# Running maxima of the edge phase in chunks of 128 edges on 128 partitions

## What was changed

The turned logits stand on 128 partitions (visit, head, chunk) with 128 edges each instead of 16 partitions with 1024, so that one transpose each way takes the place of eight. The running maxima go forward and backward inside each chunk; then the ends of the chunks are turned to a row, two short scans run over the chunks, their results are turned back, and two joins give each chunk what came before and after it. The table of penalties is built in the node phase with 448 columns per chunk, stored, and loaded once per visit on 64 partitions. The order of logits, exponentials and messages inside their tiles changes from (chunk, visit, head) to (visit, head, chunk). In the diff P = 128, C = 8, H = 8.

```diff
@@ -42,6 +42,12 @@
 SUMS = H * HW + H
 EDGE = P + C * T + 2 * C
 K = V // 2
+JHC = 2 * H * C
+Q = 32
+TB = 3 * P + 2 * Q
+TP = P
+TR = 2 * C
+TN = TR * P
 SLOTS = 4
 GSLOTS = 7
...
@@ -168,10 +173,9 @@
         sb, ps, sem = kit.sb, kit.ps, kit.sem
 
         with ExitStack() as early:
-            starts, d_lin, dp_lin = (
-                early.enter_context(nc.sbuf_tensor(n, [P, EL], I32)) for n in ("starts", "d_lin", "dp_lin"))
-            d16 = early.enter_context(nc.sbuf_tensor("d16", [P, EL], U16))
-            pen = early.enter_context(nc.sbuf_tensor("pen", [P, EL], BF16))
+            d_ext = early.enter_context(nc.sbuf_tensor("d_ext", [TP, TN + 2], I32))
+            d16 = early.enter_context(nc.sbuf_tensor("d16", [TP, TN], U16))
+            tabs = early.enter_context(nc.sbuf_tensor("tabs", [TP, TR, TB], BF16))
             gcol, gcol_t, gcol_n = (early.enter_context(nc.sbuf_tensor(n, [P, 2], I32)) for n in ("gcol", "gcol_t", "gcol_n"))
             gcol_b = early.enter_context(nc.sbuf_tensor("gcol_b", [P, 2], F32))
             grow_n = early.enter_context(nc.sbuf_tensor("grow_n", [1, G - 1], I32))
...
@@ -330,10 +334,9 @@
                 load_xT(c)
                 load_x(c)
             sp.wait_ge(derived, 1)
-            sp.dma_start(scr["dst16"].rearrange("(p n) -> p n", p=P), d16[:, :]).then_inc(stored, 16)
+            sp.dma_start(scr["dst16"].rearrange("(p n) -> p n", p=TP), d16[:, :]).then_inc(stored, 16)
             sp.wait_ge(derived, 2)
-            sp.dma_start(scr["pen"][0:EP].rearrange("(p n) -> p n", p=P), pen[:, :]).then_inc(stored, 16)
-            sp.dma_start(scr["pen"][EP:EP + 1].rearrange("(p n) -> p n", p=1), pen[0:1, 0:1]).then_inc(stored, 16)
+            sp.dma_start(scr["tabs"].rearrange("(p g) c n -> p (g c) n", g=2), tabs[:, :, :]).then_inc(stored, 16)
             sp.wait_ge(visits_ok, 1)
             sp.dma_start(scr["visit_tile_f"].rearrange("(a n) -> a n", a=1), tile_f[:, :]).then_inc(stored, 16)
 
...
@@ -530,15 +533,43 @@
                     dve.tensor_scalar(passed[0:n, c, :], vrow_f[0:n, :], gcol_b[0:n, c:c + 1], None,
                                       ALU.is_ge).then_inc(passed_ok, 1)
 
+            own = d_ext[:, 1:TN + 1].rearrange("p (r n) -> p r n", n=P)
+            NEXT, BACK, CUM, START, CUMB = 3 * P, 3 * P + Q, slice(0, P), slice(P, 2 * P), slice(2 * P, 3 * P)
+
             def short_dst():
-                dve.tensor_copy(d16[:, :], d_lin[:, :]).then_inc(derived, 1)
+                dve.tensor_copy(d16[:, :], d_ext[:, 1:TN + 1]).then_inc(derived, 1)
 
             def run_starts():
-                dve.tensor_tensor(starts[:, :], d_lin[:, :], dp_lin[:, :], ALU.not_equal).then_inc(step, 1)
+                dve.tensor_tensor(tabs[:, :, START], own, d_ext[:, 0:TN].rearrange("p (r n) -> p r n", n=P),
+                                  ALU.not_equal).then_inc(tabled, 1)
+
+            def apart_before():
+
+                dve.tensor_tensor(tabs[:, :, CUM], own, d_ext[:, 0:TN:P].unsqueeze(2).broadcast_to([TP, TR, P]),
+                                  ALU.not_equal).then_inc(tabled, 1)
+                dve.wait_ge(tabled, 2)
+                dve.memset(tabs[:, 0:TR:C, CUM], 1.0).then_inc(tabled, 1)
+
+            def apart_after():
+
+                dve.tensor_tensor(tabs[:, :, CUMB], own, d_ext[:, P + 1:TN + 2:P].unsqueeze(2).broadcast_to([TP, TR, P]),
+                                  ALU.not_equal).then_inc(tabled, 1)
+                dve.wait_ge(tabled, 4)
+                dve.memset(tabs[:, C - 1:TR:C, CUMB], 1.0).then_inc(tabled, 1)
+
+            def chunk_rows():
+
+                dve.wait_ge(tabled, 5)
+                for g in range(2):
+                    rows = slice(g * C, g * C + C)
+                    for to, of in ((NEXT, P - 1), (BACK, 2 * P)):
+                        dve.tensor_copy(tabs[:, rows, to:to + Q].rearrange("p c (a n) -> p c a n", n=C),
+                                        tabs[:, rows, of].unsqueeze(1).unsqueeze(1).broadcast_to([TP, C, Q // C, C])) \
+                            .then_inc(tabled, 1)
 
             def penalties():
-                dve.wait_ge(step, 8)
-                dve.tensor_scalar(pen[:, :], starts[:, :], NEG, None, ALU.mult).then_inc(derived, 1)
+                dve.wait_ge(tabled, 9)
+                dve.tensor_scalar(tabs[:, :, :], tabs[:, :, :], NEG, None, ALU.mult).then_inc(derived, 1)
 
             def visit_rows():
 
...
@@ -884,8 +920,8 @@
                 sp.dma_start(edge[:, s, j, :], io["edge"][row_of(g), :, :].rearrange("a p c -> (a p) c")).then_inc(in_[s], 16)
                 sp.dma_start(d16r[:, s, j, :], scr["dst16"].rearrange("(g n) -> g n", n=GE)[row_of(g), :]
                              .broadcast_to([P, GE])).then_inc(in_[s], 16)
-                sp.dma_start(penr[H * j:H * j + H, s, :], scr["pen"][row_of(g * GE, GE + 1)].rearrange("(a n) -> a n", a=1)
-                             .broadcast_to([H, GE + 1])).then_inc(in_[s], 16)
+                sp.dma_start(tabr[C * H * j:C * H * (j + 1), s, :],
+                             scr["tabs"][row_of(g), :, :].broadcast_to([H, C, TB])).then_inc(in_[s], 16)
                 sp.dma_start(er3[:, s, j, :], scr["er"][:, row_of(t), :].rearrange("p a c -> p (a c)")).then_inc(in_[s], 16)
 
...
@@ -1150,19 +1187,38 @@
                 m4 = msg[:, b, 0:n, 0:H * HW].rearrange("p c (h w) -> p c h w", w=HW)
                 dve.tensor_tensor(m4[:, :, :, 0:DH],
                                   gat[:, row_of(at), 0:n, 0:D].rearrange("p a c (h d) -> p (a c) h d", h=H),
-                                  ps_p.rearrange("p (c j h) -> p c j h", j=2, h=H)[:, 0:n, j, :].unsqueeze(3)
+                                  ps_p.rearrange("p (j h c) -> p j c h", j=2, h=H)[:, j, 0:n, :].unsqueeze(3)
                                   .broadcast_to([P, n, H, DH]),
                                   ALU.mult).then_inc(msg_ok, 1)
 
+            BACK_SCANNED, ENDS_TURNED, CARRIES_SCANNED, CARRIES_TURNED, JOINED_BEFORE = 1, 3, 5, 6, 7
+
             def scans(k, s):
+                crossed = k * JOINED_BEFORE
                 dve.wait_ge(eT_ps, k + 1)
-                dve.tensor_tensor_scan(ps_e[0:2 * H, 0:GE], penr[:, s, 0:GE], ps_e[0:2 * H, 0:GE], NEG,
+                dve.tensor_tensor_scan(ps_e[:, 1, :], tabr[:, s, P:2 * P], ps_e[:, 0, :], NEG,
                                        ALU.add, ALU.max).then_inc(runf_ok, 1)
+                dve.wait_ge(runf_ok, k + 1)
+                dve.tensor_tensor_scan(ps_e[:, 2, ::-1], tabr[:, s, 2 * P:P:-1], ps_e[:, 1, ::-1], NEG,
+                                       ALU.add, ALU.max).then_inc(crossing, 1)
+                dve.wait_ge(crossing, crossed + BACK_SCANNED)
+                for i, at in enumerate((0, P - Q)):
+                    dve.transpose(edges_of[:, i * Q:i * Q + Q], ps_e[:, 2, at:at + Q]).then_inc(crossing, 1)
+                dve.wait_ge(crossing, crossed + ENDS_TURNED)
+                dve.tensor_tensor_scan(carry[:, 1:Q], tabr[:, s, 3 * P:3 * P + Q - 1], edges_of[:, Q:2 * Q - 1], NEG,
+                                       ALU.add, ALU.max).then_inc(crossing, 1)
+                dve.tensor_tensor_scan(carry[:, 2 * Q - 2:Q - 1:-1], tabr[:, s, TB - 1:TB - Q:-1], edges_of[:, Q - 1:0:-1],
+                                       NEG, ALU.add, ALU.max).then_inc(crossing, 1)
+                dve.wait_ge(crossing, crossed + CARRIES_SCANNED)
+                dve.transpose(carried[:, :], carry[:, :]).then_inc(crossing, 1)
+                dve.wait_ge(crossing, crossed + CARRIES_TURNED)
+                dve.scalar_tensor_tensor(ps_e[:, 3, :], tabr[:, s, 0:P], carried[:, Q - 1:Q], ps_e[:, 2, :],
+                                         ALU.add, ALU.max).then_inc(crossing, 1)
                 if not known(k, 1):
                     dve.wait_ge(m_ps, k)
-                dve.wait_ge(runf_ok, k + 1)
-                dve.tensor_tensor_scan(runm[:, ::-1], penr[:, s, GE:0:-1], ps_e[0:2 * H, GE - 1::-1], NEG,
-                                       ALU.add, ALU.max).then_inc(runm_ok, 1)
+                dve.wait_ge(crossing, crossed + JOINED_BEFORE)
+                dve.scalar_tensor_tensor(runm[:, :], tabr[:, s, 2 * P:3 * P], carried[:, Q:Q + 1], ps_e[:, 3, :],
+                                         ALU.add, ALU.max).then_inc(runm_ok, 1)
 
...
@@ -1314,10 +1370,8 @@
             def turn_logits(k, s):
                 pe.wait_ge(e_ok, k + 1)
                 if not known(k, 1):
-                    pe.wait_ge(runm_ok, k)
-                for c in range(C):
-                    last = pe.transpose(ps_e[0:2 * H, c * P:(c + 1) * P], e[:, c * 2 * H:(c + 1) * 2 * H], ident[:, :])
-                last.then_inc(eT_ps, 1)
+                    pe.wait_ge(runf_ok, k)
+                pe.transpose(ps_e[:, 0, :], e[:, :], ident[:, :]).then_inc(eT_ps, 1)
 
             def turn_maxima(k, s):
                 pe.wait_ge(runm_ok, k + 1)
@@ -1325,10 +1379,7 @@
                     pe.wait_ge(mend_ok, k)
```

(59 more changed lines are left out.)

## The program it belongs to

```python
feat_src = (feat @ W_n).reshape(N, H, D)                       # H = 8, D = 32
el = jnp.einsum('nhd,hdt->nht', feat_src, attn_l)              # er, em alike
e = (left + right + em_e) / 3.0                                # [E, H], from el[src], er[dst], em
e = jnp.where(e > 0, e, NEG_SLOPE * e)
e_max = jax.ops.segment_max(e, dst, num_segments=N)
e_exp = jnp.exp(e - e_max[dst])
e_sum = jax.ops.segment_sum(e_exp, dst, num_segments=N)
msg = feat_src[src] * (e_exp / e_sum[dst])[:, :, None]
rst = jax.ops.segment_sum(msg, dst, num_segments=N)
```

## Where the time went without the edit

| | |
|---|---|
| median of three executions | 3124.01 us (3116.37 to 3127.91) |
| profiled execution, time and span | 3127.9 us, 3126.0 us |
| busy in the span: TensorE, VectorE | 2864.9 us (92%), 2634.9 us (84%) |
| busy in the span: ScalarE, GpSimd | 1699.5 us (54%), 1614.5 us (52%) |
| first gather of the edge phase | 363.9 us |
| end of the last gather of the edge phase | 2171.3 us |
| busy in 1000 to 1500 us: TensorE, VectorE | 464.11 us, 469.26 us |
| busy in 1000 to 1500 us: ScalarE, GpSimd | 321.55 us, 379.88 us |
| granted TensorE clock in 1000 to 1500 us | 0.99 |

### One profiled run, no edit

How to read it: one execution, slowest core, us unless ns; L and a number is a source line. 1 busy time by engine, 2 the same in 40 slices (tenths; PEclk the granted TensorE clock), 3 DMA queues, 4 the chain that set the end, 5 groups by cost and what they waited for, 6 DMA issues and landing times. The chain is left out here.

```text
span 3126.0 us, 74943 instructions
## 1 busy us (share of the span) xinstructions
PE 2864.9 (92%) x21342; PEld 2372.5 (76%) x21343; DVE 2634.9 (84%) x4799; ACT 1699.5 (54%) x5754; POOL 1614.5 (52%) x1721
## 2 busy tenths in 40 slices
PE   8996599998999999999999999999499999999999
PEld 6565477777777777777777777777388888888899
DVE  5676699998999998899999999999687777777776
ACT  6552256665666666666666666666443333333343
POOL 3777677777777777777777777775000000000000
PEclk9998799999999999999999999999699999999999
DMA  8678867776677767676767767775210000000000
GB/s 317 214 252 301 308 199 209 201 207 197 203 217 208 204 206 199 199 211 200 210 200 200 209 200 216 205 209 151 85 55 22 21 22 21 22 21 18 18 23 11
DMA packets 275739, 499.69 MB, mean 160 GB/s; under 512 B 80615, under 2 KB 177410, under 8 KB 268816
## 3 DMA queue, kind: packets, MB, share of 16 engines
q0 software_dynamic: 85264, 282.10, 31.1%
q1 hardware_dynamic: 190336, 215.88, 21.5%
HBM read 410.22 MB, written 87.57 MB: 159 GB/s over the span
## 5 line engine op out<-in xcount | busy, mean ns | idle before, releaser
L946 POOL DMA_INDIRECT gat<-scratch_table,idx x1356 | 1307.3, 964 | 419.1 <-issue 409.1
L1344 PE MATMUL ps_s<-msg,oh 128*128 128x272 f32 x3992 | 1023.6, 405 | 105.9 <-ACT tmp L1015 56.0
L1344 PEld LDWEIGHTS ps_s<-msg,oh 128*128 128x128 f32 x3992 | 738.5, 192 | 253.8 <-ACT tmp L1015 106.7
L1024 ACT ACTIVATE acc<-acc,sc 128x33 f32<-128x33 f32 x2000 | 458.8, 340 | 221.0 <-DVE acc L1138 219.3
L1635 ACT ACTIVATE h<-ps_h,fsh,fsc 128x512 f32<-128x512 f32 (+1 forms) x416 | 291.1, 751 | 507.8 <-PE ps_h L1849 507.8
L1151 DVE TENSOR_TENSOR msg<-gat,ps_m 128x2048 f32<-128x2048 f32 x250 | 558.7, 2276 | 0.5 <-ACT ps_m L1030 0.5
L1588 POOL DMA_DIRECT2D out<-y x13 | 9.9, 758 | 896.7 <-DVE y L1803 896.7
L1015 ACT ACTIVATE tmp<-ps_s,sc 128x33 f32<-128x33 f32 x2000 | 386.7, 305 | 17.2
L1004 ACT CAST oh<-ps_o 128x1024 f32<-128x1024 bf16 x250 | 259.3, 1037 | 141.5 <-PE ps_o L1281 131.4
L1678 DVE CAST h_hi<-h 128x1024 fp32r<-128x1024 f32 (+1 forms) x208 | 137.3, 660 | 200.7 <-ACT h L1635 200.5
L1164 DVE TENSOR_TENSOR_SCAN runm<-penr,ps_e 16x1024 f32<-16x1024 bf16 x125 | 284.3, 2274 | 12.8
(11 more groups left out here) (222 smaller groups left out, 5133.0 us busy)
## 6 DMA issues: line engine op xcount, KB each, us to landing
d16r<-scratch_dst SPq DMA_DIRECT2D x250, 256.0 KB
scratch_acc<-acc SPq DMA_DIRECT2D x250, 136.0 KB
scratch_ahead<-stage SPq DMA_DIRECT2D x26, 1152.0 KB, 5.1
gat<-scratch_ahead POOLq DMA_DIRECT2D x26, 1152.0 KB
edge<-in_edge SPq DMA_DIRECT2D x250, 88.0 KB
gat<-scratch_table,idx POOLq DMA_INDIRECT x1356
scratch_table<-stage POOLq DMA_DIRECT2D x49, 144.0 KB, 5.2
xq<-in_xT SPq DMA_DIRECT2D x7, 896.0 KB, 10.5
```

The lines of the kernel that those rows point to most:

```text
L946: pool.indirect_dma_start(out=gat[:, s, c, :], out_offset=None, in_=scr["table_rows"], in_offset=bass.IndirectOffsetOnAxis(ap=rows[:, at:a ...
L1024: act.mul(acc[:, new, cols], acc[:, old, cols], sc[:, j, 0, h:h + 1]).then_inc(scaled, 1)
L1344: last = pe.matmul(ps_s[j][:, 0:SUMS], oh[:, s, j, c, :], msg[:, 2 * (s % 2) + j, c, :], start=(c == 0), stop=(c == n - 1), skip_group_che ...
```

## Measured

Change in run time: +0.35%.

The changed kernel takes 3135.54 us (median of 7 executions, 3134.52 to 3144.64) and the kernel before, on the same chip, 3125.64 us (7 executions). The ratio is 1.0035 with a 95% interval of 1.002 to 1.0051: slower by a third of a per cent, though VectorE is busy 2384.0 us instead of 2634.9 and TensorE 2732.3 instead of 2864.9.

A forecast was written before the change was run, and what follows sets the result against it. The prediction took GpSimd's end-to-end gathers to bound the edge phase, with VectorE waiting for them. About 5 us won back after the last gather, against 2 us lost in the node phase, led to 3120 us, range 3104 to 3134.

The forecast's parts named there:

- 2 us lost in the node phase: Node phase: building the 448-column table adds some 10 us of VectorE work, of which 2 us lie on the path.
- 5 us won back at the end of the edge phase: After the last gather: two pairs of shorter scans and turns on VectorE give back about 5 us.
- gathers set the pace of the edge phase: Edge phase: GpSimd issues gathers end to end, 14.5 us a pair; VectorE's saving does not shorten them.
- VectorE saves about 1.5 us a step: Edge phase: VectorE saves roughly 1.5 us a pair, 180 us in all, through shorter scans.
- The way to the other side: Node phase delayed in full by table work and store, gathers slowed by 1%: 10 plus 17 minus 5 us, 3146 us.
- A loss of over 0.5%: Whole kernel: the outcome of being slower by over 0.5%, chance 0.12.

## Review

### Why the prediction was wrong

The prediction was no measurable change, 3120 us with a range of 3104 to 3134. The kernel took 3135.54 us, 0.35% more than before. The main cause is the new table of penalties. With the table neither made nor stored nor loaded, and the chunked maxima kept, the kernel took 1.0006 times the time before (0.9997 to 1.0015); with the new node phase, which makes and stores the table, in front of the old edge phase, 1.0024 times (1.0015 to 1.0032), so 0.24 of the 0.35% come with the node phase alone. The prediction had two terms wrong, 2 us lost in the node phase and 5 us won back at the end of the edge phase. With the 7.7 and 0 us that the profiles show, its sum from 3124 would have been 3131.7 us.

*That gathers set the pace of the edge phase, and that VectorE's saving there is worth nothing, held.* GpSimd issued gathers for 892.0 of 900 us after the change, as before. With half the gathers left out, one execution of each kernel, the changed one was 31 us faster (3046.96 against 3078.12 us) in spite of its later start, and with all gathers nothing of this shows.

*That the node phase has some 10 us more VectorE work, of which 2 us lie on the path, failed in its second half.* The work was sized well: 11.9 us of passes against 3.8 before. Of the 8.1 us more, most was on the path: the first gather into the staging tile started 6.5 us later and the edge phase 7.7. Over all profiles the edge phase started at 369.85 to 371.54 us in the four kernels that make the whole table, and at 363.37 and 363.87 in the two with the old node phase, 6.0 to 8.2 us later. The passes stand between the statistics of the tiles; ScalarE waits for these, up to 2.25 us at a time, and TensorE for ScalarE. TensorE was busy 32.00 of 32.0 us between 30 and 62 us before, and 26.46 after; with four passes taken out it was back at 32.00, and the edge phase began at 366.59 us instead of 371.54. VectorE's busy share, 25.33 of 32 us before, looked like room for 6.7 us, but it could not be used: a pass of 2.27 us and the statistics of two tiles behind it, 1.33 us, make 3.6 us for two tiles, and TensorE needs 2.16 us for two. The tiles measured ahead had run out by 43 us, where TensorE first stood idle, and it could not make up what it lost, as it was busy for all of the 18 us from 62 to 80 us, before and after the change. A start that slips in this phase is carried on, because the staging gathers and then the edge gathers follow end to end: from the first staging gather to the edge phase it took 284.6 to 287.7 us in all eight profiles.

*That 5 us come back after the last gather failed.* That stretch took 43.4 us before and 43.5 after. Counted from VectorE's first scan there to the feed-forward phase, 1.5 us came back (45.1 us instead of 46.7), but VectorE stood 1.6 us further behind the last gather than before. The scans did get shorter, but the turned maxima and the turned logits wait in TensorE's order behind segment sums: VectorE waited 2.00 us for the one (1.56 before) and 2.57 us for the other (2.22 before). The segment sum ahead of the turned logits took 6.62 us instead of 5.51, as TensorE was granted 0.50 of its clock for 5.4 us of it instead of 3.1.

*That VectorE saves about 1.5 us a step was too much.* Its own terms, 4.55 us of scans against 2.1 of new work and 1.2 of waits, give 1.25. The chain of maxima fell by more, by 2.0 us, from 4.64 to 2.65; but 1.36 us of idle time stood right behind it instead of 0.21, and the wait for the logits' sums grew too. Where VectorE set the pace, with half the gathers left out, a step got shorter by 0.33 us, from 14.10 to 13.77. Where that idle time stands the program loads two registers; the profile names no releaser, and that these loads had been hidden behind the long scan was not tried by itself.

*The way to the other side was named and under-weighted.* It held a node phase delayed in full, 10 us, which is near the 7.7 measured, and slower gathers beside it, 17 us, which were not seen: that stretch took 1804.2 to 1815.2 us in four profiles with the new edge phase and 1804.5 and 1807.4 us in two with the old one. A loss of over 0.5%, to which the prediction gave 0.12, was not measured either (0.35%).

What stays open is the split of the table's cost. With four of the passes out the ratio was 1.003 (1.0021 to 1.0039), and with the per-visit loads out 1.0031 (1.0021 to 1.0041); both intervals hold the 1.0035 of the whole, so the time alone separates neither. In the profiled executions, one of each kernel, the first staging gather fell from 84.64 us to 79.98 without the four passes and to 76.88 without passes, run starts and store (78.14 before the change), so by the profiles the passes are the larger part of the node phase's loss. Whether the new edge phase costs some 3 us of its own was not separated from the spread.

### What to carry to other kernels

Before shortening a step, find the engine that issues end to end in it: busy time and idle time marked as its own issue have to be added, for GpSimd looked 75% busy here and was full. Work that is moved into an earlier phase has to be priced where it lands; an engine with 20% of idle time had no room here, as its pieces feed an engine that has none and the work came in passes longer than an item of that pipeline. When a short chain takes the place of a long instruction, look at what had been hidden behind the long one.

### What the runs showed of the hardware

A scan over 128 elements on each of 128 partitions took 0.42 us and one over 1024 on 16 partitions 2.27 us, so the slope is (2275 - 419) / 896 = 2.07 ns an element, and some 0.15 us are fixed; a multiplication over 2048 elements took 2.28 us, 1.11 ns an element. The Trainium skill, "DVE: opcode table, instruction layouts, handler registers and perf-mode slots", section "Datapath and trigger behaviour", says that the built-in scan runs at half throughput. These numbers agree roughly: 2.07 is 1.9 times 1.11.

A gather kept GpSimd busy for 0.96 us with 0.30 us between two, whether VectorE was busy 94% of the stretch (965 ns before) or 80% (962 ns after). The Trainium skill, "DMA: Bandwidth & Descriptors", section "Latency and other measured facts", gives about 1 us to the first byte of a transfer on the software path, which GpSimd drives, and calls it the emission overhead. No trace here shows a first byte; the 0.96 us for which GpSimd was busy with each gather is of that size.

After the last gather TensorE, busy 23.4 of 43.5 us, was granted 0.78 of its clock on average, and the 16 matmuls of the segment sums of one visit took 6.62 us there, after 3.43 us of idle time, instead of 3.93 in the full stretch. From 2191.6 to 2197.0 us the clock was 0.50, the lower of its two levels (1.2 GHz). Before the change the average was 0.78 as well; these matmuls took 5.51 us, after 3.24 us of idle time, with 0.50 granted from 2179.0 to 2182.1 us.

The clock also fell a little where TensorE got less to do: between 420 and 2100 us it was busy 1555.5 us and was granted 0.99 of its clock before the change, and 1430.2 us and 0.97 after it, a mean of the two levels (2.4 and 1.2 GHz).
